# Expert tiles with one fp32 product in place of split fp32r products, and the bias row of the weights brought in by DMA

### What is the reference?

```python
x = x + 0.5 * ffn(layernorm(x))
x = x + attn(layernorm(x))
x = x + 0.5 * ffn(layernorm(x))

# ffn: D = 128, F = 512, 8 experts, top 2
logits = x @ router_w + router_b
scores, idx = top_k(logits, 2); gates = softmax(scores)
for e in range(8):
    h = relu(x @ W1[e] + b1[e])
    y = h @ W2[e] + b2[e]
    out += y * gate_of_expert[e]

# attn: 16 heads of 8
q = elu(x @ Wq + bq) + 1
k, v = ((x @ Wd + bd) @ Wu + bu) per head; k = elu(k) + 1
out = (q (k^T v)) / (q sum(k) + 1e-6) @ Wo + bo
```

### Which lines change?

Weights, rows and hidden values are kept once, as fp32, and each of the two products of a tile is made in fp32: one of 512 columns for the up product in place of three, and four of 128 columns for the down product in place of eight of 256. The remainders xl and hl, y_high and the product with centre go. Rows 0 to 126 of W1, Wq, Wd and router_w are loaded in two DMAs, the bias goes by DMA into row 127, and a copy of the old last row is broadcast to all partitions; VectorE subtracts it from rows 0 to 126. The up-front order of the engines is rearranged accordingly. The diff, cut to its core:

```diff
-        W1p, W2p = sb("W1p", [P, E, 2, F], f32r), sb("W2p", [P, E * FC, 2, D], f32r)
+        W1s, W2s = sb("W1s", [P, E, F]), sb("W2s", [P, E * FC, D])
         b2_all = sb("b2_all", [P, E * D])
-        rw_raw, rw = sb("rw_raw", [P, E]), sb("rw", [P, E])
-        rb_row = sb("rb_row", [1, E])
-        wq_raw, wq = sb("wq_raw", [P, D]), sb("wq", [P, D])
-        bq_row = sb("bq_row", [1, D])
-        wd_raw, bd_row = sb("wd_raw", [P, R]), sb("bd_row", [1, R])
+        rw, rw_last = sb("rw", [P, E]), sb("rw_last", [P, E])
+        wq, wq_last = sb("wq", [P, D]), sb("wq_last", [P, D])
+        wd, wd_last = sb("wd", [P, R]), sb("wd_last", [P, R])
...
-        ident, centre = sb("ident", [P, P]), sb("centre", [P, P])
-        e_last = sb("e_last", [1, P])
-        b1_h, b1_l = sb("b1_h", [E, F], f32r), sb("b1_l", [E, F], f32r)
-        last_of = sb("last_of", [E, E, P], f32r)
+        ident = sb("ident", [P, P])
...
-        xh, xl = sb("xh", [P, 2, P], f32r), sb("xl", [P, 2, P], f32r)
+        xT = sb("xT", [P, 2, P])
...
-        hh, hl = sb("hh", [P, 2, F], f32r), sb("hl", [P, 2, F], f32r)
-        y_high = sb("y_high", [P, 2, D])
+        hT = sb("hT", [P, 2, F])
-        y_high = sb("y_high", [P, 2, D])
...
-        b1_raw = y_units[0:E, 0, :, :, :].rearrange("p a b c -> p (a b c)")
-        last_f = y_units[0:E, 1:3, :, :, :].rearrange("p u a b c -> p (u a b) c")
+        w1_last = y_units[:, :, :, :, :].rearrange("p u a b c -> p (u a b c)").rearrange("p (e f) -> p e f", e=E)
...
+            def with_bias(dst, last, w, bias, signal):
+
+
+                for r in (slice(0, EVEN), slice(EVEN, LAST)):
+                    sp.dma_start(dst[r, :], w[r, :]).then_inc(signal, 16)
+                sp.dma_start(dst[LAST:P, :], bias.rearrange("(a n) -> a n", a=1)).then_inc(signal, 16)
+                sp.dma_start(last[:, :], w[LAST:P, :].rearrange("a n -> (a n)").partition_broadcast(P)).then_inc(signal, 16)
+
             load_x(0)
-            sp.dma_start(rw_raw[:, :], router_w[:, :]).then_inc(s_rw, 16)
-            sp.dma_start(rb_row[:, :], router_b.rearrange("(a n) -> a n", a=1)).then_inc(s_rw, 16)
-            for g in range(1, GROUPS):
+            load_x(1)
+            with_bias(rw, rw_last, router_w, router_b, s_rw)
+            for g in range(2, GROUPS):
                 load_x(g)
             for c in range(2):
-                sp.dma_start(W1p[:, c * E // 2:(c + 1) * E // 2, 1, :].bitcast(fp32),
-                             W1[c * E // 2:(c + 1) * E // 2, :, :].rearrange("e p f -> p e f")).then_inc(s_wraw[c], 16)
-                if c == 0:
-                    sp.dma_start(b1_raw[:, :], b1[:, :]).then_inc(s_b1, 16)
-            for dst, src in ((wq_raw[:, :], Wq[:, :]), (wd_raw[:, :], Wd[:, :]), (wu_raw[0:R, :], Wu[:, :]),
-                             (wu_raw[R:R + 1, :], bu.rearrange("(a n) -> a n", a=1)), (wo[:, :], Wo[:, :]),
-                             (bo_row[:, :], bo.rearrange("(a n) -> a n", a=1)), (bq_row[:, :], bq.rearrange("(a n) -> a n", a=1)),
-                             (bd_row[:, :], bd.rearrange("(a n) -> a n", a=1))):
+                e = slice(c * E // 2, (c + 1) * E // 2)
+                for r in (slice(0, EVEN), slice(EVEN, LAST)):
+                    sp.dma_start(W1s[r, e, :], W1[e, r, :].rearrange("e p f -> p e f")).then_inc(s_wraw[c], 16)
+                sp.dma_start(W1s[LAST:P, e, :], b1[e, :].unsqueeze(0)).then_inc(s_wraw[c], 16)
+                sp.dma_start(w1_last[:, e, :], W1[e, LAST, :].partition_broadcast(P)).then_inc(s_wraw[c], 16)
+            with_bias(wq, wq_last, Wq, bq, s_w)
+            with_bias(wd, wd_last, Wd, bd, s_w)
...
-            for e in range(4):
-                w1_high(e)
-            w2_high(0)
-            for e in range(4, E):
-                w1_high(e)
-            w2_high(1)
-            for q in range(HG, GROUPS):
+            first_normalise(4, range(GT))
+            first_copy_xT(4)
+            first_normalise(5, range(GT))
+            first_copy_xT(5)
+            for q in range(6, GROUPS):
...
-            for e in range(E):
-                fold_w1(e)
             for q in range(HG, GROUPS):
                 first_transpose(q)
                 first_logits(q)
-            pe.wait_ge(s_w, 128)
-            pe.wait_ge(s_wl, E)
-            M.matmul(bank[5][:, 0:D], centre[:, :], wq_raw[:, :], start=True, stop=False)
-            M.matmul(bank[5][:, 0:D], e_last[:, :], bq_row[:, :], start=False, stop=True)
-            M.matmul(bank[6][0:R, 0:P], wd_raw[:, :], centre[:, :], start=True, stop=False)
-            M.matmul(bank[6][0:R, 0:P], bd_row[:, :], e_last[:, :], start=False, stop=True).then_inc(s_fw, 1)
-            pe.wait_ge(s_fr, 3)
+                if q == HG:
+                    pe.wait_ge(s_w, 192)
+                    pe.wait_ge(s_wdc, 1)
+                    M.transpose(bank[6][0:R, 0:P], wd[:, :], ident[:, :]).then_inc(s_fw, 1)
+            pe.wait_ge(s_fr, 1)
+            pe.wait_ge(s_wqc, 1)
...
-            pe.wait_ge(s_w2l, 2)
-            pe.wait_ge(s_fr, 4)
+            for c in range(2, 4):
+                pe.wait_ge(s_wraw[c], 16)
+            pe.wait_ge(s_wc, 2)
+            pe.wait_ge(s_fr, 2)
...
             def up(n):
-                w = W1p[:, :, :, :].rearrange("p e a f -> p (e a f)")
+                w = W1s[:, :, :].rearrange("p e f -> p (e f)")
                 e, o = expert[n], bank[1][:, :]
-                pe.wait_ge(s_xl, n + 1)
+                pe.wait_ge(s_xT, n + 1)
                 wait(pe, s_hb, n)
-                M.matmul(o, xh[:, n % 2, :], w[:, bass.ds(e * (2 * F), F)], start=True, stop=False)
-                M.matmul(o, xl[:, n % 2, :], w[:, bass.ds(e * (2 * F), F)], start=False, stop=False)
-                M.matmul(o, xh[:, n % 2, :], w[:, bass.ds(e * (2 * F) + F, F)], start=False, stop=True).then_inc(s_up, 1)
+                M.matmul(o, xT[:, n % 2, :], w[:, bass.ds(e * F, F)], start=True, stop=True).then_inc(s_up, 1)
...
             def down(n):
-                w = W2p[:, :, :, :].rearrange("p g a d -> p (g a d)")
-                e, o = expert[n], bank[4][:, 0:2 * D]
-                pe.wait_ge(s_hl, n + 1)
+                w = W2s[:, :, :].rearrange("p g d -> p (g d)")
+                e, o = expert[n], bank[4][:, 0:D]
+                pe.wait_ge(s_hT, n + 1)
                 wait(pe, s_y, n)
                 for c in range(FC):
-                    wc = w[:, bass.ds(e * (2 * F) + c * 2 * D, 2 * D)]
-                    M.matmul(o, hh[:, n % 2, c * P:(c + 1) * P], wc, start=(c == 0), stop=False)
-                    last = M.matmul(o, hl[:, n % 2, c * P:(c + 1) * P], wc, start=False, stop=(c == FC - 1))
+                    last = M.matmul(o, hT[:, n % 2, c * P:(c + 1) * P], w[:, bass.ds(e * F + c * D, D)], start=(c == 0), stop=(c == FC - 1))
...
-            def w1_low(e):
-                dv.wait_ge(s_wh, e + 1)
-                V.tensor_tensor(W1p[:, e, 1, :], bank[4 + e % 4][:, :], W1p[:, e, 0, :], ALU.subtract).then_inc(s_wl, 1)
-
-            def w2_low(c):
-                dv.wait_ge(s_w2h, c + 1)
-                g = slice(c * E * FC // 2, (c + 1) * E * FC // 2)
-                V.tensor_tensor(W2p[:, g, 1, :], W2p[:, g, 1, :].bitcast(fp32), W2p[:, g, 0, :], ALU.subtract).then_inc(s_w2l, 1)
+            def less_last(w, last):
+
+                return V.tensor_tensor(w, w, last, ALU.subtract)
+
+            def w1_less_last(c):
+                dv.wait_ge(s_wraw[c], 64)
+                e = slice(c * E // 2, (c + 1) * E // 2)
+                less_last(W1s[0:LAST, e, :], w1_last[0:LAST, e, :]).then_inc(s_wc, 1)
...
+            w1_less_last(0)
+            w1_less_last(1)
+            dv.wait_ge(s_w, 192)
+            less_last(wd[0:LAST, :], wd_last[0:LAST, :]).then_inc(s_wdc, 1)
+            less_last(wq[0:LAST, :], wq_last[0:LAST, :]).then_inc(s_wqc, 1)
...
-            def x_low(n):
-                dv.wait_ge(s_xh, n + 1)
-                V.tensor_tensor(xl[:, n % 2, :], bank[0][:, 0:P], xh[:, n % 2, :], ALU.subtract).then_inc(s_xl, 1)
-
-            def h_low(n):
-                dv.wait_ge(s_hh, n + 1)
-                V.tensor_tensor(hl[:, n % 2, :], bank[2][:, :], hh[:, n % 2, :], ALU.subtract).then_inc(s_hl, 1)
-
-            def y_first(n):
+            def y(n):
                 dv.wait_ge(s_dn, n + 1)
-                V.tensor_tensor(y_high[:, n % 2, :], bank[4][:, 0:D], b2_all[:, bass.ds(expert[n] * D, D)], ALU.add).then_inc(s_yh, 1)
-
-            def y(n):
-                dv.wait_ge(s_yh, n + 1)
                 wait(dv, s_st[n % YB], 16 * stores_of(n % YB, n))
                 wait(dv, s_sc[n % YB], 16 * scatters_of(n % YB, n))
-                V.tensor_tensor(yt[:, n % YB, :], bank[4][:, D:2 * D], y_high[:, n % 2, :], ALU.add).then_inc(s_y, 1)
+                V.tensor_tensor(yt[:, n % YB, :], bank[4][:, 0:D], b2_all[:, bass.ds(expert[n] * D, D)], ALU.add).then_inc(s_y, 1)
```

(93 more changed lines are left out.)

10 lines of the change are left out of this document (3 added, 7 removed).

### What does the profiler show before the change?

One profiled execution on the slowest core, in us unless ns is written; L12 is line 12 of the kernel. 1 busy time (PEld: TensorE's weight loads), 2 busy tenths in 40 slices (PEclk: granted clock), 3 DMA queues, 4 the chain that ended last, 5 costly groups with the idle time before them and its releaser, 6 DMA issues.

```text
span 629.9 us, 12118 instructions
## 1 busy us (share of the span) xinstructions
PE 517.9 (82%) x3146; PEld 423.7 (67%) x3146; DVE 405.1 (64%) x1455; ACT 311.4 (49%) x734; POOL 303.2 (48%) x365
## 2 busy tenths in 40 slices
PE   5596759999988898879788978987888999998960
PEld 4333538888877777767677767776767787776750
DVE  7764355566546798576754679865766556666656
ACT  4235325655545566545344546754644555555520
POOL 5788077500007882345620488414555027777740
PEclk9999999999988999998888999988989999999995
DMA  8722213322324221012223332101123332222407
GB/s 273 221 61 86 49 52 108 93 59 60 96 69 99 73 62 27 27 49 73 82 74 99 82 86 63 35 19 51 52 70 87 103 82 72 73 77 74 114 27 200
DMA packets 71751, 51.31 MB, mean 81 GB/s; under 512 B 10191, under 2 KB 65398, under 8 KB 71690
## 3 DMA queue, kind: packets, MB, share of 16 engines
q1 hardware_dynamic: 63274, 33.50, 20.2%
q0 software_dynamic: 8416, 17.06, 9.2%
HBM read 25.95 MB, written 25.03 MB: 81 GB/s over the span
## 4 chain that ended last, share of the span: by engine, by line
PE 48%; DVE 20%; issue 10%; DMA 7%; ACT 6%; POOL 6%; SPq 3%; DVEq 0%; POOLq 0%; ACTq 0%
PE bank L776 7%; PE bank L766 7%; PE bank L777 6%; PE bank L758 4%; DVE X L1156 4%; PE bank L760 3%; PE bank L759 3%; DMA y_units<-expert_rows,result_i 3%; POOL y_units L454 3%; PE bank L697 3%; POOL expert_rows_by_token L462 2%; PE bank L666 2%; PE bank L751 2%; DMA slot_rows<-fill 2%; DVE hl L1126 2%
## 5 line engine op out<-in xcount | busy, mean ns | idle before, releaser
L1126 DVE TENSOR_TENSOR hl<-bank,hh 128x512 fp32r<-128x512 f32 x156 | 107.7, 690 | 122.8 <-ACT hh L559 119.2
L776 PE MATMUL bank<-W2p,hh 128*128 x624 | 170.6, 306 | 3.6 <-DVE yt L1136 3.1
L405 POOL DMA_INDIRECT slot_rows<-XN,slot_i x128 | 128.5, 1004 | 74.3 <-DVE slot_i L970 38.0
L777 PE MATMUL bank<-W2p,hl 128*128 x624 | 157.5, 285 | 0.0
L454 POOL DMA_INDIRECT y_units<-expert_rows,result_i x96 | 93.2, 971 | 128.7 <-DMA expert_rows<-yt 69.4
L776 PEld LDWEIGHTS bank<-W2p,hh 128*128 128x128 f32 x624 | 121.3, 194 | 15.3 <-issue 10.9
L555 ACT ACTIVATE hb<-bank 128x512 f32<-128x512 f32 x156 | 93.6, 600 | 71.8 <-PE bank L760 71.5
L777 PEld LDWEIGHTS bank<-W2p,hl 128*128 128x128 f32 x624 | 121.5, 195 | 0.0
L551 ACT ACTIVATE xh<-bank 128x128 fp32r<-128x128 f32 x156 | 43.3, 278 | 141.9 <-PE bank L751 141.9
L766 PE MATMUL bank<-ident,hb 128*128 128x128 f32 x624 | 99.0, 283 | 15.5 <-DVE hl L1126 11.2
L766 PEld LDWEIGHTS bank<-ident,hb 128*128 128x128 f32 x624 | 76.0, 145 | 45.5 <-issue 29.4
(11 more groups left out here) (186 smaller groups left out, 686.7 us busy)
## 6 DMA issues: line engine op xcount, KB each, us to landing
xg<-slot_rows SPq DMA_DIRECT2D x156, 66.0 KB, 1.9
expert_rows<-yt SPq DMA_DIRECT2D x117, 64.0 KB, 1.5
slot_rows<-fill SPq DMA_DIRECT2D x32, 66.0 KB, 1.8
X<-in_L_attn_x_dram SPq DMA_DIRECT2D x8, 256.0 KB, 4.8
W1p<-in_L_ffn_W_dram SPq DMA_DIRECT2D x2, 1024.0 KB, 9.3
slot_rows<-XN,slot_i POOLq DMA_INDIRECT x128, 2.7
out_dram<-X SPq DMA_DIRECT2D x16, 128.0 KB
y_units<-expert_rows_by_token SPq DMA_DIRECT2D x8, 256.0 KB, 5.4
```

Source lines behind the costliest of these rows:

```text
L405: G.indirect_dma_start(out=xs[phase], out_offset=bass.IndirectOffsetOnAxis(ap=slot_i[:, layer, t, k:k + 1], axis=0), in_=rows, in_offset=N ...
L776: M.matmul(o, hh[:, n % 2, c * P:(c + 1) * P], wc, start=(c == 0), stop=False)
L777: last = M.matmul(o, hl[:, n % 2, c * P:(c + 1) * P], wc, start=False, stop=(c == FC - 1))
L1126: V.tensor_tensor(hl[:, n % 2, :], bank[2][:, :], hh[:, n % 2, :], ALU.subtract).then_inc(s_hl, 1)
```

### What were the times without the change?

| what | value |
|---|---|
| time, median of 3 | 635.14 us (635.05 to 636.51) |
| the profiled execution's own time | 631.67 us |
| its span, first to last instruction | 629.9 us |
| TensorE (PE) busy | 517.9 us, 82% |
| VectorE (DVE) busy | 405.1 us, 64% |
| ScalarE (ACT) busy | 311.4 us, 49% |
| GpSimd (POOL) busy | 303.2 us, 48% |
| mean granted TensorE clock | 0.958 |
| fold of W1 on TensorE | from 28.14 us to 53.4 us |
| first expert tile's transpose starts | 85.86 us |
| L1126, hl on DVE | x156, 107.7 us busy, 690 ns each |
| L1122, xl on DVE | x156, 44.0 us busy, 282 ns each |
| L1130, y_high on DVE | x156, 44.1 us busy, 283 ns each |
| L559, hh on ACT | x156, 92.7 us busy, 594 ns each |
| L766, transposes of the hidden values | idle before them 15.5 us, 11.2 of it for hl on DVE |

### Faster or slower?

Run time went down by 8.6%.

The changed kernel takes 580.1 us (median of 4 runs, 578.08 to 581.87) against 635.1 us of the kernel before on the same chip: a ratio of 0.914, 95% interval 0.9093 to 0.9187.

A forecast was written before the change was run, and what follows sets the result against it. The prediction took TensorE's queue, 82% busy, to bound the expert tiles. It summed 635 + 26 (fp32) - 16 (waits) - 16 (prologue) = 629 us; with down products perhaps saving 16 us, it put 620 us, range 604 to 636 us.

The forecast's parts named there:

- TensorE gets 0.17 us each, 26 us: Expert tiles: fp32 up product costs 0.17 us more than the three replaced, down products unchanged; 26 us over 156 tiles.
- I count 16 us of gain: Expert tiles: TensorE's waits for xl (13.1 us) and hl (11.2 us) end, some coming back elsewhere; 16 us gained.
- So the first tile starts near 67 us: Prologue: without W1's fold and split, GpSimd's first-half scatters, ending at 64.0 us, set the start; 16 us gained.
- The way to a slower kernel: Expert tiles: down products held at 1.1 us, 20 us more, removed waits mostly reappearing; about 645 us, chance of slower 0.10.

### Why was the prediction wrong?

The main cause of the 55 us is that VectorE's three instructions a tile are gone, the remainders xl and hl and the first half sum y_high, and not the form of the products. Put back into the changed kernel, with products still in fp32, they make it 622.6 us instead of 580.1 us, 43 us by the ratios. Taken out of a kernel with split products and without the fold, they bring it from 620.5 to 574.4 us, 45 us. The rest is the fold of W1: the kernel before without it took 620.5 us, 13.7 us less. The price of fp32 products is small: between two kernels with all of VectorE's work and no fold it was 2 us (620.5 and 622.6 us), and between two with little VectorE work 4 us by the ratios (574.4 and 580.1 us), which is not clear of the noise. The steps 13.7 (fold), -2 (fp32) and 43 (VectorE) lead from the kernel before to the changed one and so add up to the 55 us by construction; that VectorE's step comes out alike with either form of the products is the check.

The prediction's sum was 635 + 26 - 16 - 16 = 629 us, 49 us above the 580.1 us measured; 620 us was its forecast. Two of its terms failed, the price of fp32 (24 us too high) and the gain from VectorE (27 us too low); the prologue's 16 us was 2 us too high.

- **"TensorE gets 0.17 us each, 26 us": wrong; it measured 2 to 4 us.** The prediction took the 2.2 to 2.4 us a tile of the kernel before for TensorE's own work and laid the dearer products on top one for one. The up product was sized well: 0.86 us for 512 columns, as two fp32 products of 256 columns in 0.86 us had foretold. The Trainium skill, "FP8 and Floating Point Precision", section "TensorE Precision Notes", says that true fp32 makes 4 passes through the array; the trace is in keeping with that, as one fp32r product of 512 columns paces at 0.23 us and the fp32 one at 0.86 us, 3.7 times as long. The down products cost 0.89 us and not 0.97, so by its own work TensorE paid 0.11 us a tile, 2.30 us against 2.19 us. The step that failed is the baseline. With the remainders left out and TensorE's instructions kept, the stretch of tiles alone fell from 2.30 to 2.19 us a tile: VectorE had set part of the pace, by releasing the down product's only PSUM bank late, and removing that delay (0.11 us) just cancels the costs of the fp32 products (0.11 us), 55.2 us for 24 tiles in both kernels. In the attention stretch TensorE isn't the only limit: with VectorE's work cut, TensorE was busy 269.8 us with split products and 278.6 us with fp32 ones, but idle 37.5 and 30.9 us, so the stretch differs by only 2.2 us.
- **"I count 16 us of gain" from the waits for VectorE: the other failed step, the right mechanism at about a third of its size, which was 43 us.** It was summed from the waits listed for xl and hl, 24 us, with a deduction for waits that would turn up elsewhere. Leaving xl and hl out of the kernel before gave 32 us, and adding y_high to the changed kernel cost 12 us. The list misses three things. A late step of attention on VectorE shows as a wait for that step: 7.4 us for LG, the routing logits, vanished. A stall under the tail of a matmul's recorded time shows as no wait at all; at 0.11 us a tile, that would be 84 x 0.11 = 9 us in the attention stretch, by estimate. And in the attention stretch only 19.6 us of the 32.7 us were idle time of TensorE; 13.1 us were shorter busy time, with the granted clock at 0.98 instead of 0.95. The clock alone accounts for that by estimate: 37.6 us of the stretch were at half clock before and 10.2 us after, which is 13.7 us of lost work less. The prediction has no term for it. What set the clock stays open. In the three kernels with all of VectorE's work and its waits it was 0.93 to 0.95, and in the two with little of that work 0.98, whichever the products. But with xl and hl left out of the kernel before it was still 0.95, and with stand-ins for them in the changed kernel that TensorE doesn't wait for, VectorE busier than ever (69% of the span), it was 0.98 in an execution of 604.6 us, while other executions of the same kernel took 611 to 613 us, with a lower mean clock over the whole (0.957 to 0.965, against 0.969).
- **"So the first tile starts near 67 us", 16 us from the prologue: about right, but not for the reason given.** It started at 68.2 us, and 15.6 us were won by tile 12; the fold left out by itself gave 13.7 us on the whole. That the start was foretold so closely is luck. GpSimd's scatters weren't the gate: they ended at 62.5 us, and tile 0 waited, with 3.0 us of idle TensorE time, for VectorE's table of the second half's rows. And the start of 85.9 us used for the kernel before was that of tile 1; tile 0's transpose started at 81.4 us.
- **The way to a slower kernel, down products at 1.1 us with the waits turning up elsewhere: neither happened.** Eight fp32 instructions of 128 columns took 0.89 us. The four of the output projection had taken 0.55 us, start to start, from a place where other kinds of products meet, and the pace of a long row could not be read from them. Of the waits, that for yt grew from 2.1 to 7.5 us in the attention stretch, against 25 us of xl, hl and LG gone.

Is VectorE's work dear because TensorE waits for its results, or by being in the queue? Both count. With stand-ins for xl and hl at their places in VectorE's queue, which read a constant table and which TensorE doesn't wait for, and with y_high, the changed kernel took 611.4 us, against 593.4 us with y_high alone and 622.6 us with all three waited for. Some of the 611.4 us is GpSimd's, as its scatters took 1066 ns instead of 987 ns beside these stand-ins, and how much is not known. The rest has a way through the queue: the stand-ins come ahead of yt, which releases the bank, and TensorE's waits for yt were 20.1 us in the attention stretch against 11.1 us with y_high alone. The Trainium skill says in "DVE: scalar operands, raw-bit mode, write accounting and state across instructions", section "Flops that outlive an instruction", that VectorE's queue is one in-order queue. The traces agree: in the kernel before y_high could have started when the down product's last instruction ended, at 124.01 us, but starts at 124.39 us, right behind hl (123.78 us, 0.69 us long); with hl left out y_high starts 0.15 us after its product's end (121.20 us after 121.05 us).

### What carries over to other kernels?

A small instruction on a half-busy engine can set the pace of a busier one, if it stands in an in-order queue between a product and the release of its only PSUM bank: 292 ns a tile cost 12 us over 156 tiles here, a part of it through a lower granted clock. When TensorE looks busy all the time, don't take its period for its work; compare the same step in neighbouring periods, and look for one that starts at a fixed distance behind another engine's end, 0.23 to 0.24 us here. When two traces are compared, take out what the granted clock did first, and see where each traced execution lies among those of its kernel. When a change moves work between engines, price the work removed by what stands behind it in its queue, and not only by the waits listed for it.

### What was not expected of the hardware?

- The fp32 products cost little against the split ones: 0.86 us instead of 0.69 us for the up product, and 0.89 us instead of about 0.97 us for the down product, whose eight loads of weights (193 ns each in the records) hide but for 0.03 us.
- TensorE's busy time hides stalls: four transposes that take 0.44 us of the chain show 0.60 us busy, enough to cover a wait of 0.2 us for a PSUM bank.
- The same kernel with the same instructions took 604.1 us at a mean granted clock of 0.971 and 612.2 us at 0.957, and the work lost at half clock, 8.7 us by estimate, accounts for it.
- Beside VectorE instructions with both inputs in SBUF GpSimd's indirect DMA issues were longer, 1066 ns instead of 987 ns, while those with an input in PSUM, as many and nearly as long, left them at 987 ns.
